# Hadamard matrix and low queries on GpSimd, masks from constants, the down weights' Hadamard in two fp32r parts, weights loaded in pieces of 256 KB, and all orders anew

### What is the reference?

```
x = x + attn_a(layernorm(x))   # 16 heads of 16, causal, softmax, over 2048 rows
x = x + ffn(layernorm(x))
x = x + attn_b(layernorm(x))   # a sequence of length 1: the softmax is 1, so this is x @ Wv.T @ Wout.T
x = x + ffn(layernorm(x))      # the same weights again
```

```
def ffn(x):
    x = fwht(x * SU_ug) / 64
    up, gate = x @ W_up.T * (Wscale_up * 64), x @ W_gate.T * (Wscale_gate * 64)
    x = fwht(silu(gate) * up * SU_dp) / 64          # over 1024
    return x @ W_down.T * (Wscale_dp * 64)
```

### Which lines change?

- The 128x128 Hadamard matrix is built by GpSimd (14 additions and subtractions, as before on VectorE), and a rounded fp32r copy of it is added. VectorE's list begins with its fills and constants.
- The low parts of the queries: ScalarE makes two masked fp32 copies instead of one, and GpSimd makes one subtraction for each g; VectorE's four operations are gone.
- The masks of the scores ("edge", "ones") come from columns that the host adds to the small input (from 26 KB to about 92 KB) by three VectorE operations; GpSimd's fills and selections are gone, and one edge tile serves where there were four.
- The down weights are split by ScalarE (high) and GpSimd (low), four steps each, and their Hadamard product is two fp32r matmuls for each 512 columns instead of one in fp32.
- The down weights and the up and gate weights are loaded in 256 KB pieces, at most two under way; the value weights are loaded on the SP queue behind the input.
- The orders of all four lists, the banks and the warm-up matmuls (46, 10, 10, 12 become 41, 9, 26, 4) are new.

The orders, cut to the start of each list after the change:

```
+PE = [(("warm", 41), ()), (("turn", 0, 0), ("U0",)), (("turn", 0, 1), ("U1",)), (("warm", 9), ()), (("q", 0), ("U2",)), (("q", 1), ("U3",)),
+    (("turn", 1, 1), ("M0",)), (("turn", 1, 0), ("M1",)), (("warm", 26), ()), (("turn", 2, 1), ("T1",)), (("turn", 2, 0), ("U0",)),
+    (("warm", 4), ()), (("k", 0, 0), ("U1",)), (("turn", 3, 1), ("U2",)), (("k", 0, 1), ("M1",)), (("M", 0, 0, 0, 0), ("T1", "M0")),
+    (("M", 0, 0, 0, 1), ("U0", "U1")), (("k", 1, 0), ("U2",)), (("M", 0, 1, 0, 1), ("T1", "M0")), (("M", 0, 1, 0, 0), ("U0", "U1")),
+    (("turn", 4, 0), ("U3",)), (("T", 0, 0), ("U2",)), (("M", 0, 1, 1, 1), ("T1", "M0")), (("turn", 4, 1), ("U2",)),
...
+DVE = [("places",), ("gains",), ("stat", 0), ("edges",), ("stat", 1), ("stat", 2), ("low", 0, 0), ("low", 0, 1), ("stat", 3), ("stat", 4),
+    ("low", 1, 0), ("stat", 5), ("low", 1, 1), ("low", 2, 1), ("low", 2, 0), ("low", 3, 1), ("max", 0, 0, 0, 0), ("max", 0, 0, 0, 1),
+    ("combine", 0, 0), ("max", 0, 1, 0, 1), ("max", 0, 1, 0, 0), ("low", 4, 0), ("max", 0, 1, 1, 1), ("max", 0, 1, 1, 0), ("low", 3, 0),
...
+ACTS = [("w_high", 0), ("norm", 0), ("w_high", 1), ("high", 0, 0), ("high", 0, 1), ("norm", 1), ("norm", 2), ("split_q", 0), ("high", 1, 0),
+    ("norm", 3), ("high", 1, 1), ("norm", 4), ("high", 2, 1), ("high", 2, 0), ("split_k", 0, 0), ("high", 3, 1), ("split_q", 1), ("norm", 5),
+    ("split_k", 1, 0), ("high", 4, 0), ("rows", 0, 0), ("raw_high", 2), ("split_k", 0, 1), ("high", 4, 1), ("w_high", 2), ("high", 3, 0),
...
+POOL = [("hadamard",), ("w_low", 0), ("root", 0), ("masks",), ("root", 1), ("root", 2), ("w_low", 1), ("root", 3), ("q_low", 0), ("root", 4),
+    ("q_high", 0), ("root", 5), ("k_low", 0, 0), ("q_high", 1), ("q_low", 1), ("k_low", 1, 0), ("raw_low", 2), ("k_low", 0, 1), ("w_low", 2),
+    ("raw_low", 0), ("k_low", 1, 1), ("raw_low", 3), ("raw_low", 1), ("k_low", 3, 1), ("k_low", 3, 0), ("k_low", 2, 0), ("k_low", 2, 1),
+    ("ug_low", 1, 0), ("ug_low", 1, 1), ("ug_low", 0, 1), ("ug_low", 0, 0), ("ug_low", 0, 2), ("ug_low", 0, 3), ("ug_low", 1, 2), ("ug_low", 1, 3),
+    ("root_own", 0, 0), ("root_own", 0, 1), ("root_own", 1, 0), ("root_own", 2, 0), ("root_own", 1, 1), ("root_own", 2, 1)]
```

The rest of the diff, cut to its core:

```diff
         vecs, sign_rows = sb("vecs", [P, SMALL_N]), sb("sign_rows", [P, 2, D])
@@ -253,7 +256,7 @@
         arena("down", 2 * size([P, KF, D]))
         fly = [over("down", f"fly{i}", [P, KF, D], fp32, i * size([P, KF, D])) for i in range(2)]
         dn = [over("down", f"dn{i}", [P, KF, D], fp32r, i * size([P, KF, D])) for i in range(2)]
-        q32 = sb("q32", [P, G, OWN])
...
+                sp.dma_start(w_raw[:, 2, :, :], w_v.rearrange("(k p) n -> p k n", p=P)).then_inc(sem("w_in2"), 16)
...
-                sp.dma_start(dn_raw[:], w_dnT.rearrange("(f p) n -> p f n", p=P)).then_inc(sem("dn_in"), 16)
+
+                for i in range(DN_PIECES):
+                    f = slice(KF // DN_PIECES * i, KF // DN_PIECES * (i + 1))
+                    if i >= 2:
+                        sp.wait_ge(sem(f"dn_in{i % 2}"), 16 * (i // 2))
+                    sp.dma_start(dn_raw[:, f, :], w_dnT[P * f.start:P * f.stop, :].rearrange("(f p) n -> p f n", p=P)).then_inc(sem(f"dn_in{i % 2}"), 16)
...
-                for k in range(KD):
-                    sp.dma_start(ug_raw[:, k, :], w_ugT[P * k:P * k + P, :]).then_inc(sem("ug_in"), 16)
+                for i in range(UG_PIECES):
+                    k, a = divmod(i, UG_PIECES // KD)
+                    cols = slice(CH * a, CH * a + CH)
+                    if i >= 2:
+                        sp.wait_ge(sem(f"ug_in{i % 2}"), 16 * (i // 2))
+                    sp.dma_start(ug_raw[:, k, cols], w_ugT[P * k:P * k + P, cols]).then_inc(sem(f"ug_in{i % 2}"), 16)
...
+                def low_queries(g):
+                    wait_for(pool, ("split_q", g))
+                    views = [t[:, g, :, :].rearrange("p h (c q) -> p h c q", c=MC) for t in (qsp[1], q32)]
+                    nc.gpsimd.tensor_tensor(views[0], views[1], qm[:, g, :, :, :].rearrange("p c h q -> p h c q").bitcast(fp32), ALU.subtract).then_inc(sem("q_low"), 1)
...
+                def low_raw(n):
+                    wait_for(pool, ("raw_high", n))
+                    f = slice(2 * n, 2 * n + 2)
+                    nc.gpsimd.tensor_tensor(dn_raw_low[:, f, :], dn_raw[:, f, :], dn_raw_high[:, f, :].bitcast(fp32), ALU.subtract).then_inc(sem("raw_low"), 1)
...
-                def edges():
-
-                    nc.gpsimd.memset(ones[:], 0.0).then_inc(sem("edges_filled"), 1)
-                    for r in range(R):
-                        nc.gpsimd.memset(edge[r][:], 0.0).then_inc(sem("edges_filled"), 1)
-                    pool.wait_ge(sem("edges_filled"), 1 + R)
-                    for r in range(R):
-                        nc.gpsimd.affine_select(out=edge[r][:], in_=edge[r][:], compare_op=ALU.is_ge, fill=MASKED,
-                                                base=LAST_PLACE - CORES * (P // R * r + 2), pattern=[[-1, P]], channel_multiplier=CORES)\
-                            .then_inc(sem("edge_cut"), 1)
-                    pool.wait_ge(sem("edge_cut"), R)
-                    for n, t in enumerate([ones] * R + edge):
+                def hadamard_levels():
+                    src, n, span = ident, 0, 1
+                    pool.wait_ge(sem("ident_set"), 1)
+                    while span < P:
+                        dst = had if src is not had else had_tmp
+                        a = src[:].rearrange("p (a two h) -> p a two h", two=2, h=span)
+                        b = dst[:].rearrange("p (a two h) -> p a two h", two=2, h=span)
                         if n:
-                            pool.wait_ge(sem("rows_set"), n)
-                        first = P // R * (n % R)
-                        nc.gpsimd.memset(t[first:first + 2, :], 1.0).then_inc(sem("rows_set"), 1)
-                    pool.wait_ge(sem("rows_set"), 2 * R)
-                    pool.sem_inc(sem("edges"), 1)
+                            pool.wait_ge(sem("had_level"), n)
+                        nc.gpsimd.tensor_tensor(b[:, :, 0, :], a[:, :, 0, :], a[:, :, 1, :], ALU.add).then_inc(sem("had_level"), 1)
+                        nc.gpsimd.tensor_tensor(b[:, :, 1, :], a[:, :, 0, :], a[:, :, 1, :], ALU.subtract).then_inc(sem("had_level"), 1)
+                        src, n, span = dst, n + 2, 2 * span
+                    assert src is had
+                    pool.wait_ge(sem("had_level"), n)
+                    nc.gpsimd.tensor_copy(had_r[:], had[:]).then_inc(sem("had_set"), 1)
...
-                    pe.wait_ge(sem("dn_in"), 16)
+                    wait_for(pe, ("raw_low", n))
                     pe.wait_ge(sem("had_set"), 1)
-                    nc.tensor.matmul(bank(o), had[:], dn_raw[:, 2 * n:2 * n + 2, :].rearrange("p f n -> p (f n)"), start=True, stop=True).then_inc(sem("hd"), 1)
+                    for i, part in enumerate((dn_raw_high, dn_raw_low)):
+                        last = nc.tensor.matmul(bank(o), had_r[:], part[:, 2 * n:2 * n + 2, :].rearrange("p f n -> p (f n)"), start=(i == 0), stop=(i == 1))
+                    last.then_inc(sem("hd"), 1)
...
+                def high_raw(n):
+                    for i in range(2):
+                        act.wait_ge(sem(f"dn_in{i}"), 8 * DN_PIECES)
+                    nc.scalar.copy(dn_raw_high[:, 2 * n:2 * n + 2, :], dn_raw[:, 2 * n:2 * n + 2, :]).then_inc(sem("raw_high"), 1)
...
-                    nc.scalar.copy(q32[:, g, :], src).then_inc(sem("q_copied"), 1)
+                    for h in range(RH):
+                        nc.scalar.activation(q32[:, g, h, :], src, ACT.Identity, scale=vec("parity", h, 1)).then_inc(sem("q_copied"), 1)
...
-                for n, w in enumerate((w_q, w_k, w_v)):
+                act.dma_start(vecs[:], small).then_inc(sem("small_in"), 16)
+                for n, w in enumerate((w_q, w_k)):
                     act.dma_start(w_raw[:, n, :, :], w.rearrange("(k p) n -> p k n", p=P)).then_inc(sem(f"w_in{n}"), 16)
-                    if n == 0:
-                        act.dma_start(vecs[:], small).then_inc(sem("small_in"), 16)
...
-                def hadamard_levels():
-                    src, n, span = ident, 0, 1
-                    dve.wait_ge(sem("ident_set"), 1)
-                    while span < P:
-                        dst = had if src is not had else had_tmp
-                        a = src[:].rearrange("p (a two h) -> p a two h", two=2, h=span)
-                        b = dst[:].rearrange("p (a two h) -> p a two h", two=2, h=span)
-                        if n:
-                            dve.wait_ge(sem("had_level"), n)
-                        nc.vector.tensor_tensor(b[:, :, 0, :], a[:, :, 0, :], a[:, :, 1, :], ALU.add).then_inc(sem("had_level"), 1)
-                        nc.vector.tensor_tensor(b[:, :, 1, :], a[:, :, 0, :], a[:, :, 1, :], ALU.subtract).then_inc(sem("had_level"), 1)
-                        src, n, span = dst, n + 2, 2 * span
```

(101 more changed lines are left out.)

38 lines of the change are left out of this document (17 added, 21 removed), and 70 rows, old and new, of the table PE.

### Where does the old version spend its time?

One profiled execution on the slowest core, in us unless ns is written; L12 is line 12 of the kernel. 1 busy time (PEld: TensorE's weight loads), 2 busy tenths in 40 slices (PEclk: granted clock), 3 DMA queues, 4 the chain that ended last, 5 costly groups with the idle time before them and its releaser, 6 DMA issues.

```text
span 183.4 us, 5613 instructions; the slowest of 8 cores (177.4 to 183.4 us)
## 1 busy us (share of the span) xinstructions
PE 165.2 (90%) x2466; PEld 129.6 (71%) x2466; DVE 127.6 (70%) x267; ACT 85.6 (47%) x150; POOL 41.5 (23%) x66
## 2 busy tenths in 40 slices
PE   6859878799999999949999999999888899699994
PEld 4638645657877877645756769888776788588893
DVE  5894899778998765734589999998117347766231
ACT  2182998524323663841545455877840323234310
POOL 7764292223100002200000750102801010210000
PEclk9988999579999999996999999999999999999999
DMA  5991007060000000093000000000000000000001
GB/s 154 221 337 43 0 0 232 0 232 0 0 4 0 0 4 4 3 365 154 4 0 4 4 5 4 4 7 4 4 0 0 4 0 0 0 0 4 0 0 57
DMA packets 6103, 8.50 MB, mean 46 GB/s; under 512 B 448, under 2 KB 5568, under 8 KB 5824
## 3 DMA queue, kind: packets, MB, share of 16 engines
q1 hardware_dynamic: 5120, 7.34, 12.3%
q10 hardware_dynamic: 960, 0.81, 1.5%
HBM read 7.89 MB, written 0.26 MB: 44 GB/s over the span
## 4 chain that ended last, share of the span: by engine, by line
PE 73%; DVE 19%; issue 3%; ACT 3%; POOL 1%; DVEq 0%; POOLq 0%
PE banks L674 12%; PE banks L566 10%; PE banks L594 8%; PE banks L514 7%; PE banks L530 7%; DVE mx L886 5%; PE banks L501 5%; PE banks L701 5%; PE banks L575 3%; DVE stats L862 2%; PE banks L618 2%; PE banks L469 2%; PE banks L690 2%; PE banks L536 2%; PE banks L477 2%
## 5 line engine op out<-in xcount | busy, mean ns | idle before, releaser
L886 DVE TENSOR_REDUCE mx<-banks 128x2 f32<-128x1024 f32 x40 | 48.0, 1220 | 12.2 <-PE banks L530 6.7
L776 ACT ACTIVATE probs<-banks 128x960 f32<-128x960 f32 (+2 forms) x40 | 33.8, 896 | 22.2 <-PE banks L575 22.2
L674 PE MATMUL banks<-ug,oxT 128*128 128x512 f32 x96 | 24.3, 399 | 0.5 <-DVE oxT L994 0.5
L566 PE MATMUL banks<-qsp,khi 32*128 32x256 f32 (+7 forms) x384 | 23.3, 306 | 0.1
L530 PE MATMUL banks<-khi,qm 32*128 32x512 f32 x80 | 18.7, 504 | 2.6 <-DVE mx L886 2.4
L594 PE MATMUL banks<-probs,v_aug 128*17 128x128 f32 (+7 forms) x768 | 18.6, 242 | 2.4 <-issue 2.3
L674 PEld LDWEIGHTS banks<-ug,oxT 128*128 128x128 f32 x96 | 17.2, 188 | 4.1 <-DVE oxT L994 0.7
L566 PEld LDWEIGHTS banks<-qsp,khi 32*128 32x128 f32 x384 | 16.6, 189 | 4.5 <-issue 2.2
L401 POOL TENSOR_TENSOR ug<-ug_raw,ug 128x512 fp32r<-128x512 f32 x8 | 11.0, 1401 | 35.8 <-DVE ug L936 35.8
L396 POOL TENSOR_TENSOR klo<-k,khi 128x512 fp32r<-128x512 f32 x8 | 10.2, 1277 | 39.3 <-ACT k L751 39.3
L594 PEld LDWEIGHTS banks<-probs,v_aug 128*17 128x17 f32 x768 | 15.2, 97 | 4.2 <-issue 2.9
(11 more groups left out here) (133 smaller groups left out, 289.7 us busy)
## 6 DMA issues: line engine op xcount, KB each, us to landing
ug_raw<-w_ugT SPq DMA_DIRECT2D x2, 1024.0 KB, 9.1
xin<-x SPq DMA_DIRECT2D x3, 512.0 KB, 12.1
dn_raw<-w_dnT SPq DMA_DIRECT2D x1, 1024.0 KB, 7.0
xin<-x SPq DMA_DIRECT2D x2, 256.0 KB, 7.0
gate_row<-gate_rows SPq DMA_DIRECT2D x1, 512.0 KB, 4.1
w_raw<-w_q ACTq DMA_DIRECT2D x1, 256.0 KB, 4.6
resid<-x_own SPq DMA_DIRECT2D x1, 256.0 KB, 4.0
w_raw<-w_k ACTq DMA_DIRECT2D x1, 256.0 KB, 8.4
```

What stands on the lines that cost most here:

```text
L566: nc.tensor.matmul(bank(o, r)[:, at:at + RH * nq], (khi, klo)[a][rows, g, keys_of], qsp[c][rows, g, :, q0:P * t + P], start=(step == 0), s ...
L674: last = nc.tensor.matmul(bankU[:, 2 * (use % 2) + which, :], own(b, t)[:, k, :], ug[a][:, k, at:at + CH], start=(i == 0), stop=(i == len( ...
L776: nc.scalar.activation(probs[:, n % PROB_SLOTS, 2 * p:2 * p + 2, 0:width], score_pair(n, p)[:, :, 0:width], ACT.Exp, scale=DH ** -0.5).the ...
L886: nc.vector.reduce_max(mx[:, g, c, 2 * h:2 * h + 2, p], maxima_pair(o), AX.X).then_inc(sem("max"), 1)
```

### How fast was the old version?

| what | value |
|---|---|
| time, median of 3 runs (lowest to highest) | 186.43 us (185.74 to 188.83) |
| the profiled execution: its own time | 185.49 us |
| its span (core 7; the others 177.4 to 181.3) | 183.4 us |
| busy: TensorE, VectorE, ScalarE, GpSimd | 90%, 70%, 47%, 23% |
| chain that ended last: TensorE, VectorE, issue, ScalarE | 73%, 19%, 3%, 3% |
| L886, the maxima of the scores on VectorE, 40 | 48.0 us busy |
| L618, the down weights' Hadamard product, 8 passes | 5.5 us busy |
| L879, the low queries on VectorE, 4 | 0.48 us each (median) |
| L386, L396, a low part of 128x512 on GpSimd | 1.27 to 1.28 us each |
| up and gate weights, 2 loads of 1 MB | 9.1 us to landing |

### What was predicted before the run?

TensorE was taken to bound the kernel from about 33 us on, VectorE the stage before; 186.4 - 2.0 - 2.0 - 1.0 - 1.0 = 180.4 us, between 176.5 and 185.0 us.

### What happened to the run time?

New time over old: 1.0244, so slower.

The kernel became slower: 189.68 us median of 6 runs (189.51 to 190.71) against 187.63 us (184.26 to 190.27) for the kernel before in runs beside it, a ratio of 1.0244 with a 95% interval of 1.0165 to 1.0322. So it is slower beyond the noise, while the interval leaves open whether by more than 2%. The profiled execution took 190.57 us. The spans of its eight cores are 184.5 to 188.7 us, 185.8 us on average; before they were 177.4 to 183.4 us, 180.1 us on average.

The account below looks back on a forecast made before the run.

Parts of the forecast that it names:

- Pieces of 256 KB, two at a time, should leave room: 2 us saved: TensorE's 2.34 us stop while up and gate weights stream, taken for late instructions; smaller paced loads were to save 2 us.
- The rival: Up and gate weights land late, VectorE holds up maxima, stop only moves: 184 us, 187 if TensorE waits; no own chance.
- a granted clock of 0.82 between 26 and 45 us: Stage with VectorE busy 16.1 of 19 us; four low-query operations fall away, queries at once bring keys earlier: 1 us.
- The Hadamard product of the down weights, 2.0 us saved: Within TensorE's 60 to 112 us: 4.1 us becomes 2.1 us with eight fp32r matmuls of 0.27 us each.
- The start, 1 + 1 us: 1 of 4 us from Hadamard matrix build and warming matmuls at the start; 1 us from the 26 to 45 us stage.
- The first root: At the start, GpSimd has the Hadamard matrix ahead of it; one reason to count only 1 of 4 us.
- the forecast's own candidate: Queries made at once bring the keys earlier; part of the 1 us expected from 26 to 45 us.

### Why was the prediction wrong?

The forecast was 180.4 us, faster; measured were 189.68 us and a ratio of 1.0244 (1.0165 to 1.0322), slower.

**The main cause** is the load of the up and gate weights (2 MB) and where its last byte is first used. Cut into eight pieces of 256 KB, two at a time, each pair sent when the last had landed, it was complete 17.4 to 19.5 us after the first was issued, where two requests of 1 MB took 8.7 to 12.4 us. At the same time the new order had VectorE ready for its first copy of them at 83.5 to 89.2 us, where the old one came to them at 91.8 to 97.5 us. VectorE takes its steps in order, so it stood still for 3.4 to 6.6 us; TensorE, waiting for the maximum behind that copy, stood still for up to 5.2 us, and then worked at 1.2 instead of 2.4 GHz for some 7 us. With the two requests put back alone, the spans of the cores fell from 185.8 to 182.5 us on average. With seven eighths of the load left out they fell to 179.6 us, and the stretch of the scores took 58.0 us on four cores and 59.7 us on all eight, instead of 65.5 us. With the pieces alone in the kernel before, where the first use is late, the spans were 179.5 us beside 179.8 us. So it is the slow landing and the early use together.

Two things stay open. With the first use moved behind three more maxima, pieces kept, VectorE's wait was gone and nothing was gained (185.5 us): other waits took its place, the longest of them (2.4 to 2.9 us) behind two tiny VectorE steps that took 1.26 and 1.19 us instead of 0.18 us beside GpSimd's subtractions. And with the two requests in the new order the stretch of the scores still took 62.2 us against 58.6 us before, with 7.7 us at the lower clock instead of 1.3 us. Longer stops for instructions, 2.0 us on average, are part of that; the rest is not taken apart.

**"Pieces of 256 KB, two at a time, should leave room: 2 us saved"** is the step that failed. The forecast took one stop of 2.34 us of TensorE, at 79 us while the weights streamed, for instructions that come late behind the load. That it waits for instructions is right: each of the 66 stops of this kind, in the score stretch of eight profiled executions, ended 0.7 to 1.6 us after a 16 KB packet of the instruction queue had landed. That the load makes it, and that it is 2 us, is wrong. 2.34 us was the worst of eight cores; on the seven others the stops of this kind were zero to 1.1 us. In the old order they were 0.64 us on average with the two requests, 0.34 us with paced pieces and 0.36 us without the load; in the new order 2.0, 1.4 and 1.3 us (one execution each). So the pieces are worth 0.3 to 0.6 us. The rest comes without them, because the 128 matmuls ahead of that place are so small that they are done, in 2.7 us in the new order, before the next instructions have landed.

**The rival was named and priced too low.** The forecast said that pieces landing late would hold up VectorE and the maxima, 184 us, or 187 us if the wait reached TensorE. It did reach TensorE. What was missing is the clock: 6.2 us of work at half clock behind a stop of 4.5 us cost about 3.1 us more. Averaged over the cores, TensorE's waits between the first and the last product with the values grew from 1.3 to 6.0 us, and its time at the lower level from 1.3 to 10.2 us, worth at most half of the 8.9 us between. With 0.9 us of work moved into the stretch and 1.6 us saved by the cheaper Hadamard product, that is 4.7 + 4.5 + 0.9 - 1.6 = 8.5 us at most, as a stop that lies in the time at the lower level is counted twice; 6.9 us is the measured loss. The forecast read a granted clock of 0.82 between 26 and 45 us as room for a gain, and never put a price in clock on a new stop.

**The Hadamard product of the down weights, 2.0 us saved**, had the right mechanism and nearly the right size. At the full clock a group of two passes took 1.06 us before, and the two fp32r matmuls that replace it take 0.66 us: four groups save 4 x 0.40 = 1.6 us. The 4.1 us that the forecast started from are three of the four groups alone (2.01, 1.06 and 1.05 us), the first of them at the lower clock. That they come near the 4.2 us of four groups at the full clock is luck. And an fp32r matmul took 0.33 us, not 0.27 us, so that eight cost 2.6 us and not 2.1 us.

**The start, 1 + 1 us**, came true and a little more: the first product with the values came at 67.2 instead of 70.2 us on average. By the order five blocks of maxima, one turning of maxima and one block of values moved behind it, and four blocks of maxima and one of keys ahead of it; on balance that is about 0.9 us moved behind it, which leaves 2.1 us. The first root did come late, as feared (the first normalisation began at 10.5 instead of 8.9 us on the slowest cores), but not by the matrix, which was done at 6.7 us: the low part of the query weights stands ahead of the root in GpSimd's list, and waited for weights that ScalarE could round only at 7.5 us. What made more than that up was not tested by itself; the queries made at once are the forecast's own candidate.

**The end was not looked at.** The forecast said nothing of it, and the new orders lost 1.9 us there: VectorE's product stands ahead of an addition that the chain needs, TensorE stops for 1.4 us and its clock falls on seven of eight cores. With the old end, put back with the two requests, the spans fell by 2.3 us. A diff that renews all orders has to be read at the end too.

### What carries over to other kernels?

A transfer that is cut and paced lands later (19 us instead of 9 to 12 us here); before that is done, look up when its last byte is first used, and by which engine, for an engine with a fixed list then holds up everything behind that step. Price a stop of TensorE with what follows it: here each microsecond of stop brought up to one more in lost clock. And look at a stop on all cores before a gain is counted on it. Where it has no named reason, compare the time of its end with the packets of the instruction queue, and count how many small matmuls stand ahead of it.

The Trainium skill, "DMA: Bandwidth & Descriptors", "Rules for kernel authors", asks for 1 MiB or more in a DMA for the best bandwidth. The traces of the two slowest cores agree in direction: a load of 1 MB with another beside it landed after 9.1 us in the median, a piece of 256 KB, also with another beside it, after 4.6 us, so that four pairs in a row took 19 us for the same 2 MB.

### What I had not expected of the hardware

- TensorE's stops for instructions (0.2 to 3.2 us) stood at the same numbers in its stream of matmuls, 128 apart, on every core and in both orders. Where 128 small matmuls take 2.7 us, the stop is there on all eight cores even with hardly any other transfer (0.7 to 2.2 us).
- Two VectorE steps on 128x4 elements took 1.26 and 1.19 us beside GpSimd's subtractions of 128x512, and 0.18 us elsewhere.
- The same program on eight cores got quite different clocks in the same stretch. With the two loads put back, cores spent 3.4 to 17.1 us of it at the lower level and needed 59.8 to 66.7 us for it, and the slowest core sets the time.
